# Weight preparation between two phases: MLP and output weights brought forward into the last batch, rotation tables into the first

**Profile.** How to read it: one execution, slowest core, us unless ns; L and a number is a source line. 1 busy time by engine, 2 the same in 40 slices (tenths; PEclk the granted TensorE clock), 3 DMA queues, 4 the chain that set the end, 5 groups by cost and what they waited for, 6 DMA issues and landing times. The chain is left out here.

```text
span 3053.0 us, 81638 instructions
## 1 busy us (share of the span) xinstructions
PE 2891.5 (95%) x25720; PEld 2508.4 (82%) x25720; DVE 2441.0 (80%) x6766; ACT 2037.2 (67%) x4644; POOL 2050.1 (67%) x2775
## 2 busy tenths in 40 slices
PE   7999999963999999999999999999999999999996
PEld 4868686762888888888888888888888888888885
DVE  7989898747777787787777777788888888888884
ACT  6253434303777777777777777778778878777874
POOL 0323232124777887877787787888888888888884
PEclk9999999975999999999999999999999999999999
DMA  1211111152121111211111212122222211222221
GB/s 40 63 49 56 56 56 49 42 164 97 46 55 52 48 50 52 58 50 55 48 48 52 57 52 55 53 57 57 58 67 59 61 56 55 58 64 62 59 58 44
DMA packets 273028, 176.92 MB, mean 58 GB/s; under 512 B 95774, under 2 KB 270850, under 8 KB 272514
## 3 DMA queue, kind: packets, MB, share of 16 engines
q1 hardware_dynamic: 272898, 175.24, 19.8%
HBM read 103.82 MB, written 54.54 MB: 52 GB/s over the span
## 5 line engine op out<-in xcount | busy, mean ns | idle before, releaser
L1086 ACT ACTIVATE b_probs<-b_probs,b_negmax 128x256 f32<-128x256 f32 x1024 | 507.8, 497 | 77.2 <-DVE b_negmax L1212 76.4
L925 PE MATMUL b_ps<-b_wqkv,b_hT_hi 128*128 128x512 f32 x1536 | 498.1, 406 | 2.5 <-issue 1.5
L1000 PE MATMUL b_ps<-b_h2T,b_w 128*128 128x256 f16 x4224 | 473.5, 273 | 8.3 <-DMA b_h2T<-b_xh_hl 8.3
L1000 PEld LDWEIGHTS b_ps<-b_h2T,b_w 128*128 128x128 f16 x4224 | 413.6, 98 | 57.4 <-DMA b_h2T<-b_xh_hl 8.4
L457 PE MATMUL a_ps<-a_xn_hl,a_E 128*128 128x256 f16 x3072 | 342.9, 273 | 8.8 <-DVE a_E L323 8.8
L1224 DVE TENSOR_SCALAR b_probs<-b_probs,b_rinv 128x256 f32<-128x256 f32 x1024 | 337.7, 392 | 9.0
L457 PEld LDWEIGHTS a_ps<-a_xn_hl,a_E 128*128 128x128 f16 x3072 | 298.5, 98 | 43.4 <-ACT a_e L402 9.6
L925 PEld LDWEIGHTS b_ps<-b_wqkv,b_hT_hi 128*128 128x128 f32 x1536 | 283.0, 191 | 61.9 <-issue 1.9
L1212 DVE CUSTOM_DVE_ANT_0 b_probs<-b_ps,b_mask,b_rn 128x256 f32<-128x256 f32 x768 | 317.7, 479 | 0.0
L1068 ACT COPY b_probsT<-b_ps 128x512 f32<-128x512 f32 x512 | 260.7, 593 | 80.3 <-PE b_ps L941 80.3
L925 PE MATMUL b_ps<-b_wqkv,b_hT_lo 128*128 128x512 f32 x768 | 306.2, 399 | 0.0
(11 more groups left out here) (164 smaller groups left out, 6838.8 us busy)
## 6 DMA issues: line engine op xcount, KB each, us to landing
b_hx<-xs_dram SPq DMA_DIRECT2D x256, 64.0 KB, 1.9
b_rot<-rot_dram SPq DMA_DIRECT2D x128, 128.0 KB, 2.1
b_xr<-xs_dram SPq DMA_DIRECT2D x128, 128.0 KB, 2.1
xp_dram<-b_xp SPq DMA_DIRECT2D x128, 128.0 KB, 1.7
b_h<-xp_dram SPq DMA_DIRECT2D x256, 64.0 KB, 1.8
a_x_res<-in_L_attn_x_dram SPq DMA_DIRECT2D x64, 128.0 KB, 2.2
x_dram<-a_x SPq DMA_DIRECT2D x64, 128.0 KB, 1.7
xs_dram<-a_xo SPq DMA_DIRECT2D x64, 128.0 KB, 1.8
```

What stands on the lines that cost most here:

```text
L925: last = nc.tensor.matmul(ps[:, bank, :], hT[:, k, :], wqkv[:, ds(layer(s), 1), part, k, bank * INNER:(bank + 1) * INNER], start=(k == 0 a ...
L1000: last = nc.tensor.matmul(ps[:, bank, half * 2 * P:(half + 1) * 2 * P], w1[:, ds(layer(2 * j), 1), wp, k, first:first + P], h2T[:, hp, k, ...
L1086: nc.scalar.activation(probs[:, h, :], probs[:, h, :], ACT.Exp, bias=negmax[:, h:h + 1], scale=-1.0, accum_out=rowsum[:, h:h + 1]).then_in ...
```

**Timings so far.**

| what | us |
|---|---|
| median of 3 runs (lowest, highest) | 3054.91 (3054.49, 3058.88) |
| the profiled execution | 3054.79 |
| span of its profile | 3053.0 |
| TensorE busy | 2891.5 (95%) |
| last products of phase A end | 642.43 |
| first and last instruction of the preparation | 649.96, 726.69 |
| first TensorE instruction of phase B | 729.38 |
| VectorE's first operation on two windows in a row, last batch, early | 596.44, 601.04 |
| the same later, when it waits for TensorE | 611.03, 616.27 |

**Reference program.**

```python
def reference(x, wqkv, q_scale, k_scale, wo, ln_g, ln_b, w1, b1, w2, b2):
    def attn(x):
        scores = einsum('bid,bjd->bij', x, x)
        return einsum('bij,bjd->bid', softmax(scores, axis=1), x)

    def layer(x, ...):                       # 8 heads of 64, windows of 128, hidden size 682
        h = shift_token(x)                   # second half of the columns from the row before
        q, k, v = split(h @ wqkv, 3)
        q, k = l2norm(q) * q_scale, l2norm(k) * k_scale
        q, k = rotary_xpos(q, k)             # tables of cos, sin and a scale
        o = local_attention(q, k, v)         # each window looks at itself and the one before
        x = x + o @ wo
        h = layernorm(shift_token(x)) * ln_g + ln_b
        a, g = split(h @ w1 + b1, 2)
        return x + (a * gelu(g)) @ w2 + b2

    x = x + layernorm(attn(layernorm(x)))
    f = layernorm(x)
    for l in range(2):
        f = layer(f, ...)
    return x + layernorm(f)
```

**Change tried.** A class `Early` holds one region of SBUF, `front`, of 12288 float32 columns in three thirds, and small tiles; it lives through phase A and phase B. In phase A the thirds hold xnT, e32 and the even batches' xn halves, in phase B v, probs, probsT and other tiles. In the first batch's products the middle third takes pieces of the rotation tables, which GpSimd scales; in the last batch's products the region takes w1, wo and w2, with bias products on TensorE, the gain by ln_g on ScalarE, maxima on VectorE and the reduction across partitions on GpSimd. The preparation keeps the load of wqkv and the splits, in another order.

```diff
+FRONT = 3 * 4096
+ROT_WINDOWS = 4
+ROT_STEPS = LAYERS * WPB // ROT_WINDOWS
+W2_MAXIMA_AT, W1_MAXIMA_AT, SHARE_AT, SCALES_AT = 4, 6, 10, 13
...
-        xn_hl = sb("xn_hl", [P, 2, WPB, 2, D], F16)
-        xnT = sb("xnT", [P, 2, KD, S], F16)
+        xnT = early.front[:, 0:third].bitcast(F16).rearrange("p (a k s) -> p a k s", a=2, k=KD)
+        e32 = early.front[:, third:2 * third].rearrange("p (u s) -> p u s", u=2)
+        xn_even = early.front[:, 2 * third:FRONT].bitcast(F16).rearrange("p (j a d) -> p j a d", j=WPB, a=2)
+        xn_odd = sb("xn_odd", [P, WPB, 2, D], F16)
...
+            def turn_tables(g):
+
+                if g == 0:
+                    sp.wait_ge(e_lo, WPB)
...
+                k = g - 2
+                if 0 <= k < ROT_STEPS:
+                    sp.wait_ge(early.rot_scaled, k + 1)
+                    wait(sp, early.rot_out, 16 * k)
+                    sp.dma_start(rot_dram[:, k * ROT_WINDOWS:(k + 1) * ROT_WINDOWS, :], early.rot_part[k % 3]).then_inc(early.rot_out, 16)
+                if g < ROT_STEPS:
+                    wait(sp, early.rot_out, 16 * (g - 2))
+                    first_window = g * ROT_WINDOWS % WPB
+                    sp.dma_start(early.rot_part[g % 3], rot_in[:, first_window:first_window + ROT_WINDOWS, :]).then_inc(early.rot_in[g % 3], 16)
+
+            def early_weights():
+                sp.wait_ge(early.cleared, 1 + LAYERS + 1)
+                for l in range(LAYERS):
+                    w1_rows = w["w1"][l].rearrange("(k p) n -> p k n", p=P)
+                    sp.dma_start(early.w1_f[l][:, :, 0:HID], w1_rows[:, :, 0:HID]).then_inc(early.loaded_w1[l], 16)
...
+                for l in range(LAYERS):
+                    sp.dma_start(early.wo_f[l], w["wo"][l].rearrange("(h p) d -> p h d", p=P)).then_inc(early.loaded_wo, 16)
+
             for g in range(NW):
                 u = g % 2
+                turn_tables(g)
+                if g == NW - WPB:
+                    early_weights()
                 sp.wait_ge(xo_ready, g + 1)
...
+            def clear_weights():
+
+                pool.wait_ge(ctx_done, NW - WPB)
+                pool.wait_ge(e_lo, NW)
+                for l in range(LAYERS):
+                    nc.gpsimd.memset(early.w1_f[l][:, :, FULL * P:HC * P], 0.0).then_inc(early.cleared, 1)
+                nc.gpsimd.memset(early.w2_f[:, :, FULL, :], 0.0).then_inc(early.cleared, 1)
+
+            def scale_tables(k):
+                l = k * ROT_WINDOWS // WPB
...
+                nc.gpsimd.tensor_tensor(early.rot_part[k % 3], early.rot_part[k % 3], scale, ALU.mult).then_inc(early.rot_scaled, 1)
+
+            def share_tops():
+                pool.wait_ge(early.top_ready, 3)
+                nc.gpsimd.partition_all_reduce(early.top_all[:].rearrange("p n l -> p (n l)"), early.top[:].rearrange("p n l -> p (n l)"), P,
+                                               RED_MAX).then_inc(early.top_shared, 1)
+                nc.gpsimd.partition_all_reduce(early.sq_all[:], early.top_sq[:], P, RED_ADD).then_inc(early.top_shared, 1)
...
+                    if 0 < g <= ROT_STEPS:
+                        scale_tables(g - 1)
+                    if g == NW - WPB + SHARE_AT:
+                        share_tops()
...
+            def weight_maximum(m, part):
+
+                if maxima(m) == 2:
+                    l = m - W2_MAXIMA_AT
+                    dve.wait_ge(early.loaded_w2, 16 * 3)
+                    chunks_of = slice(part * (HC // 2), (part + 1) * (HC // 2))
+                    nc.vector.tensor_reduce(early.w2_max[:, l, part:part + 1], early.w2_f[:, l, chunks_of, :].rearrange("p c d -> p (c d)"),
+                                            AX.X, ALU.max, apply_absolute_value=True).then_inc(early.maxima, 1)
...
                 if more:
                     next_stats(n)
+                weight_maximum(m, 0)
...
                 if more:
                     next_norm(n)
+                weight_maximum(m, 1)
...
                     finish(g)
+                    if g == NW - WPB + SHARE_AT:
+                        tops()
+                    if g == NW - WPB + SCALES_AT:
+                        scales()
...
+                    if g == WPB:
+                        act.wait_ge(early.rot_out, 16 * ROT_STEPS)
...
+                for k in range(KD):
+                    nc.scalar.activation(early.w1_f[l][:, k, :], early.w1_f[l][:, k, :], ACT.Copy, scale=early.lg[:, l, k:k + 1]).then_inc(early.w1_gained, 1)
...
+                def biases(l):
+
+                    pe.wait_ge(early.loaded_bias, 16 * (2 + 4 * LAYERS))
+                    pe.wait_ge(early.loaded_w1[l], 48)
+                    for c in range(W1_BLOCKS):
+                        for k in range(KD):
+                            last = nc.tensor.matmul(ps[:, 4 + l, c:c + 1], early.w1_f[l][:, k, c * P:(c + 1) * P], early.lb[:, l, k:k + 1],
+                                                    start=(k == 0), stop=(k == KD - 1))
+                    last.then_inc(early.bias_done, 1)
...
                     if b < B - 1:
                         transposes(after + i - 1)
+                    elif W2_MAXIMA_AT <= i < W2_MAXIMA_AT + LAYERS:
+                        biases(i - W2_MAXIMA_AT)
```

More of the change, by code:

```diff
@@ L86, in stream_block, with __init__, sb, sem @@
     return t + t // WPB + 1
-def phase_a(nc, x_in, ident_in, x2_dram, xs_dram, xp_dram):
+class Early:
+    def __init__(self, nc, ctx):
+        def sb(name, shape, dt=F32):
+            return ctx.enter_context(nc.sbuf_tensor("b_" + name, shape, dt))
+        def sem(name):
+            return ctx.enter_context(nc.semaphore("p_" + name))
+        self.front = sb("front", [P, FRONT])
+        third = FRONT // 3
+        w1_size = KD * W1_BLOCKS * P
+        starts = (2 * third, 0)
+        self.w1_f = [self.front[:, f:f + w1_size].rearrange("p (k n) -> p k n", k=KD) for f in starts]
+        self.wo_f = [self.front[:, f + w1_size:f + w1_size + HP * D].rearrange("p (h d) -> p h d", h=HP) for f in starts]
+        self.w2_f = self.front[:, third:third + LAYERS * HC * D].rearrange("p (l c d) -> p l c d", l=LAYERS, c=HC)
+        self.head_scale = self.front[:, third:third + LAYERS * 4 * DH].rearrange("p (l n d) -> p l n d", l=LAYERS, n=4)
+        rot_size = ROT_WINDOWS * 4 * DH
+        first = third + LAYERS * 4 * DH
+        self.rot_part = [self.front[:, first + u * rot_size:first + (u + 1) * rot_size].rearrange("p (w n) -> p w n", w=ROT_WINDOWS) for u in range(3)]
+        self.b1_f, self.b1 = sb("b1_f", [P, LAYERS, W1_BLOCKS]), sb("b1", [P, LAYERS, W1_BLOCKS])
+        self.lg, self.lb = sb("lg", [P, LAYERS, KD]), sb("lb", [P, LAYERS, KD])
+        self.w1_max, self.w2_max = sb("w1_max", [P, LAYERS, 2 * KD]), sb("w2_max", [P, LAYERS, 2])
+        self.top, self.top_all = sb("top", [P, 3, LAYERS]), sb("top_all", [P, 3, LAYERS])
+        self.top_sq, self.sq_all = sb("top_sq", [P, LAYERS]), sb("sq_all", [P, LAYERS])
+        self.bias_sq, self.low = sb("bias_sq", [P, LAYERS]), sb("low", [P, 3, LAYERS])
+        self.pow2, self.pow2_inv = sb("pow2", [P, 3, LAYERS]), sb("pow2_inv", [P, 3, LAYERS])
+        self.w1_scale, self.w1a_scale, self.w2_scale = sb("w1_scale", [P, LAYERS]), sb("w1a_scale", [P, LAYERS]), sb("w2_scale", [P, LAYERS])
+        self.hid_scale, self.w1a_unit, self.w2_low = sb("hid_scale", [P, LAYERS]), sb("w1a_unit", [P, LAYERS]), sb("w2_low", [P, LAYERS])
+        self.w1_unit, self.w2_unit = sb("w1_unit", [P, LAYERS]), sb("w2_unit", [P, LAYERS])
+        self.cleared, self.loaded_bias, self.loaded_w2, self.loaded_wo = (sem(n) for n in (
+            "cleared", "loaded_bias", "loaded_w2", "loaded_wo"))
+        self.loaded_w1 = [sem(f"loaded_w1_{l}") for l in range(LAYERS)]
+        self.bias_done, self.w1_gained, self.maxima, self.tops, self.top_ready, self.top_shared = (sem(n) for n in (
+            "bias_done", "w1_gained", "maxima", "tops", "top_ready", "top_shared"))
+        self.step, self.scale_ready = sem("step"), sem("scale_ready")
+        self.head_in, self.rot_scaled, self.rot_out = sem("head_in"), sem("rot_scaled"), sem("rot_out")
+        self.rot_in = [sem(f"rot_in{u}") for u in range(3)]
@@ L175, in _ @@
                 sp.dma_start(x_res[:, u, :], x_v[:, u, :]).then_inc(res_in[u], 16)
+            sp.dma_start(early.lb[:], w["ln_b"].rearrange("l (k p) -> p l k", p=P), allow_slow_non_contiguous=True).then_inc(early.loaded_bias, 16)
+            sp.dma_start(early.lg[:], w["ln_g"].rearrange("l (k p) -> p l k", p=P), allow_slow_non_contiguous=True).then_inc(early.loaded_bias, 16)
+            sp.wait_ge(early.cleared, 1)
+            for l in range(LAYERS):
+                for first_block, first_row, half in ((0, 0, 0), (HC, SECOND_REST, HID)):
+                    sp.dma_start(early.b1_f[:, l, first_block:first_block + FULL], w["b1"][l, half:half + FULL * P].rearrange("(c p) -> p c", p=P),
+                                 allow_slow_non_contiguous=True).then_inc(early.loaded_bias, 16)
```

(102 more changed lines are left out.)

159 lines of the change are left out of this document (59 added, 100 removed).

**Effect.** Change in run time: -0.43%.

The changed kernel takes 3044.51 us (3041.62 to 3048.36, 6 runs) against 3057.68 us for the kernel before in the same runs: a ratio of 0.9957, 95% interval 0.9946 to 0.9968, about 13 us faster. The profiled execution took 3045.73 us; its span is 3043.9.

A forecast was written before the change was run, and what follows sets the result against it. The change was to act on TensorE's 87 us hole between the phases, shortening the preparation; -52 + 9.5 + 8.5 + 4 = -30 us gave 3025 us, range 3010 to 3042.

The forecast's parts named there:

- -52 us for the shorter preparation: Between phases A and B: the preparation takes 23 to 27 us after the change, a saving of 50 to 54 us.
- +9.5 for the bias products: Last batch of phase A: the bias products enter gapless TensorE work and add 9 to 10 us.
- +8.5 for the table products: First batch of phase A: GpSimd's eight table pieces hold VectorE up, adding 8 to 10 us.
- +4 for VectorE in the last batch: Last batch of phase A: the x_res load and GpSimd's reciprocal roots come late, so VectorE ends after TensorE: about +4 us.
- at the full one about half, so +9 to 10 us: Last batch: bias products that took 18.9 us at the lower clock take about half at the full clock.
- about +4 us, up to +15: Last batch: VectorE, with 0.6 us to spare per window, ends later than TensorE by this much.
- x_res load behind the weights: Last batch: some 5 MB of weights queue ahead of the next x_res load, so VectorE's third window waits.
- 16 us, a third of it hidden: First batch: eight pieces, about 2.2 us each, hold VectorE up some 16 us; window slack hides about a third.
- The 7.9 us operation: Preparation of the kernel before: a one-column VectorE operation took 7.9 us during GpSimd's table product, taken as evidence for the first batch.

**Why the prediction was wrong.**

The forecast was 3025 us (3010 to 3042); 3044.5 was measured. The direction was right, the size was not: the gain is 13 us instead of some 30. The forecast added up four terms: -52 us for the shorter preparation, +9.5 for the bias products, +8.5 for the table products and +4 for VectorE in the last batch. The stages measured -54.5, then about +16 and +12 in the last batch (28.3 together), and +10.7 in the first batch. Another 6.5 us lie in stages for which the forecast had no term: 1.4 ahead of the first batch, 0.6 between the batches and 4.5 in phase B. Most of what the sum missed lies in the last batch.

**The saving in the preparation was right.** I had put it at 50 to 54 us, from the work that stays: the splits of the weights behind the load of wqkv. It fell from 77.0 to 22.4 us, 54.5 us, which is half a microsecond past the top of my figure. The loads, the bias products at the low clock, the table products and stores are no longer in series there.

**The main cause of the small gain is what three pieces of moved work cost where they were put.** Phase A became 41.0 us longer: 28.3 in the last batch, where the bias products stretched TensorE's work by 16.2 us and the reduction across partitions held VectorE up for 13.3 us, and 10.7 in the first, where the table products held it up. With the bias products, the reductions and the columns of the table products all taken out, and every load and store left in, the kernel took 3004.0 us, and the preparation started 36.7 us earlier. That is nearly the whole of the 41. The 4.3 us that are left lie nearly all in the last batch (3.7 us), where VectorE's wait for x_res and the operations that form the scales otherwise lie in the shadow of the rest.

**The bias products: the step that failed is "at the full one about half, so +9 to 10 us".** In the kernel before they took 18.9 us between the phases, at a granted clock of 0.50; I halved that for the last batch. I took the clock for a given of the batch, since TensorE had no gap there. It has no gap in the changed kernel either, yet the granted clock falls to about 0.75 as a mean over the stretch, a mix of the 2.4 and 1.2 GHz levels. It falls to 0.50 inside the first block of 44 one-column float32 records, again inside the second, and the next window's 48 products take 7.3 us instead of 5.2. The batch's TensorE stretch grew from 84.0 to 100.2 us. With the same products dealt out two at a time between the main ones, the clock stayed at 1.00 and the stretch was 92.0 us. So 8.0 us are the products, even less than my 9 to 10, and 8.2 us come from running them as a block. Nearly all of that is the clock: inside the blocks 20 records take 2.0 us at a clock of 1.00 and 11 at 0.50, and at the first of these rates the 88 records would take about 8.8 us in a block too, an estimate from these rows. So the price at the full clock was right; that the clock would stay full was not. Without the bias products the last batch was 12.3 us shorter, not 16: VectorE, 5.6 us behind since its wait for x_res, then set the pace and not TensorE. The Trainium skill, "TensorE: Matmul & The Clock Gate", Part 1, puts the cold state down to idle windows; in this trace the engine is busy in every microsecond of the stretch by its records, and the clock falls all the same. Here the trace and that rule differ, and the measurement decides. Products of other widths were not tried.

**The reduction: the term "about +4 us, up to +15" for VectorE in the last batch was too small.** It stood for the reduction across partitions, which holds up GpSimd's reciprocal roots, and for the x_res load behind the weights. I had named the cause and given it the small end. VectorE waited 13.3 us for one reciprocal root, since GpSimd stood still for 5.8 us before the reduction across partitions and 7.7 us after it, with the two reductions themselves at under a microsecond. With copies in their place both pauses were gone and the last batch was 11.2 us shorter. Only four windows start after it, in which VectorE gains 0.6 us each on TensorE, so there was no time to make it good. The kernel before shows the same pauses in its preparation, 5.6 us before the reductions and 6.9 us after them:

```profile
695.25 0.40 POOL L625 PARTITION_ALL_REDUCE p_top_all<-p_top  x1 [5.59 <-issue]
...
702.90 10.57 POOL L629 TENSOR_TENSOR p_rot_all<-p_rot_all,p_head_scale 128x4096 f32<-128x4096 f32 x1 [6.85 <-issue]
```

There VectorE waited only 2.7 us for the result. In the last batch the two pauses, less the 2.4 us that four windows make good, come to about 10 us, an estimate that could have been read from these rows. The Trainium skill, "GPSIMD Engine Reference", section 2.1, says that the first call to a freshly loaded kernel pays an instruction-memory load of about 6 us; the 5.8 us fit that, while no run here shows that code loading is what the pauses are. The two instruction queues move the same 75 and 55 packets with the reductions and with copies in their place.

**The table products: near in size by luck, wrong in mechanism.** I expected 8 to 10 us from VectorE operations that GpSimd's product would hold up (16 us, a third of it hidden, which is nearer 11 than the 8.5 that I put into the sum). It was 10.7 us, but VectorE's operations kept their lengths next to the product. The 2.4 us product stood in GpSimd's own queue ahead of the window's power, and the normalisation on VectorE waited for that: eight windows of 6.6 instead of 5.3 us. With the products cut to one column the windows were back at 5.28 us, with the tables' loads and stores unchanged. The 7.9 us operation that I had built on does show a block in the preparation of the kernel before, where the same operation took 0.16 us with GpSimd idle:

```profile
672.45 0.16 DVE L672 TENSOR_TENSOR p_top_sq<-p_top 128x1 f32<-128x1 f32 x1
...
681.77 7.91 DVE L672 TENSOR_TENSOR p_top_sq<-p_top 128x1 f32<-128x1 f32 x1
```

But it has two tensor inputs, and the operations that run beside the product in the first batch have one (statistics, their aggregate, an operation with constants). I carried it over without a row that said so; that the kind of operation makes the difference was not isolated.

**The x_res load behind the weights: right, and worth nothing here.** It held VectorE for 5.6 us in the third window, and TensorE never waited for it, as the bias products came right after. It shows once the bias products are gone, as said above. With all three costs gone the last batch is 3.7 us longer than in the kernel before, through this wait together with the 2.1 us of operations that form the scales.

**Phase B** takes 2330.5 us in the one profile of the changed kernel, 4.5 more than in the kernel before, a term that the forecast put at nothing. Five more profiles of kernels with the same phase B lie between 2328.2 and 2331.4 us, so all six are above the 2326.1 us of the one profile of before. That profile is of an execution 2.9 us below its kernel's median of 3057.68, the medians differ by 13.2 us, and the stages up to phase B alone differ by 13.6; so most of the 4.5 us is probably scatter. Whether phase B, whose tiles now lie in another region, pays some of it stays open.

**What to carry to other kernels.**

Work moved under a busy phase is free only if the engine that gets it has slack in every cycle of that phase's loop, its queue included, and it has to be priced at what it does to the work around it: look at which small operation of the loop stands behind the moved one. A 0.5 us power on the path makes a 2.4 us product in the same queue expensive. Put anything with long pauses around it (here a reduction across partitions) where nothing follows that others wait for, and mix thin matmuls in among full ones rather than run them as a block.

**What the runs showed of the hardware.**

- Two blocks of 44 records of one-column float32 products lowered TensorE's granted clock (0.71 to 0.77 over some 27 us) with no idle time in the records; the same products between float16 products of 256 columns left it at 1.00. The block cost 8.2 us more than the same products spread.
- Such records took 0.10 us each where the granted clock was 1.00 and 0.18 us where it was 0.50.
- GpSimd paused 5.8 us before and 7.7 us after two reductions across partitions that themselves take 0.4 and 0.5 us; with copies there, it paused under 1 us.
- A GpSimd product of 1,024 float32 columns (2.40 us) left VectorE's statistics on PSUM and SBUF at their lengths of 0.42 us, although beside one of 4,096 columns, in the kernel before, a one-column VectorE product took 7.9 us that took 0.16 us with GpSimd idle.
